# Splitting nearly all layer-1 tiles from unit 27 on, with more of the differences on GpSimd

## What was changed

A function gives for each unit how many tiles of each group have their difference on VectorE and how many on GpSimd. Up to unit 26 nothing differs. In units 27 to 29 it is 8 and 12 (all 20 tiles split), in unit 30 it is 6 and 12 (18 split), in unit 31 it is 8 and 9 (17 split). The weights of the plain tiles get their rounded and residual parts as well: one ScalarE copy at the end of unit 25 and one GpSimd subtraction at the start of unit 27, which TensorE waits for before that unit. Counters for the GpSimd differences and the freed product buffers are renumbered.

```diff
-DVE_LO = (2, 2, 2, 3)
-POOL_LO = (2, 2, 2, 1)
-SPLIT = tuple(a + b for a, b in zip(DVE_LO, POOL_LO))
-PLAIN = tuple(SI - n for n in SPLIT)
-REST = tuple(SI - n for n in DVE_LO)
-DMAX, LMAX, SMAX, RMAX = max(DVE_LO), max(POOL_LO), max(SPLIT), max(REST)
-NSPLIT, NPLAIN = sum(SPLIT), sum(PLAIN)
-S_AT = [sum(SPLIT[:t]) for t in range(TJ)]
-P_AT = [sum(PLAIN[:t]) for t in range(TJ)]
...
         w0_sb = sb("w0_sb", [PAIR0, TILES0, WIDE])
-        w1_sb = sb("w1_sb", [P, NPLAIN, WIDE])
-        w1_hi = sb("w1_hi", [P, NSPLIT, WIDE], f32r)
-        w1_lo = sb("w1_lo", [P, NSPLIT, WIDE], f32r)
+        w1_sb = sb("w1_sb", [P, TJ, WIDE])
+        w1_hi = sb("w1_hi", [P, TJ, SI, WIDE], f32r)
+        w1_lo = sb("w1_lo", [P, TJ, SI, WIDE], f32r)
...
             def make_plo(u, t):
-                n, k = TJ * u + t, pooled(u, t)
-                pool.wait_ge(phi_made, k + 1)
-                if k >= PLO_BUFS:
-                    pool.wait_ge(plo_used, k - PLO_BUFS + 1)
-                nc.gpsimd.tensor_tensor(z_plo[k % PLO_BUFS][:, 0:POOL_LO[t], :], zr[n % ZR_BUFS][:, 0:POOL_LO[t], :],
-                                        z_hi[n % HI_BUFS][:, DVE_LO[t]:SPLIT[t], :].bitcast(f32), ALU.subtract).then_inc(plo_made, 1)
+                n, d, m = TJ * u + t, DVE_LO[u][t], POOL_LO[u][t]
+                pool.wait_ge(phi_made, n + 1)
+                if n >= PLO_BUFS:
+                    pool.wait_ge(plo_used, n - PLO_BUFS + 1)
+                nc.gpsimd.tensor_tensor(z_plo[n % PLO_BUFS][:, 0:m, :], zr[n % ZR_BUFS][:, 0:m, :],
+                                        z_hi[n % HI_BUFS][:, d:d + m, :].bitcast(f32), ALU.subtract).then_inc(plo_made, 1)
 
...
             for u in range(UNITS):
+                if u == LATE:
+                    pool.wait_ge(w1_late_rounded, 1)
+                    nc.gpsimd.tensor_tensor(w1_lo[:, :, PLAIN_AT, :], w1_sb[:], w1_hi[:, :, PLAIN_AT, :].bitcast(f32), ALU.subtract).then_inc(w1_late_parted, 1)
                 for t in range(TJ):
-                    if t in POOLED:
-                        make_plo(u, t)
+                    make_plo(u, t)
...
             def relu1(u):
-                act.wait_ge(plo_used, NPOOLED * (u + 1))
+                act.wait_ge(plo_used, TJ * (u + 1))
...
             def round_phi(u, t):
                 n = TJ * u + t
                 act.wait_ge(zr_made, n + 1)
-                nc.scalar.activation(z_hi[n % HI_BUFS][:, DVE_LO[t]:SPLIT[t], :], zr[n % ZR_BUFS][:, 0:POOL_LO[t], :], ACT.Copy).then_inc(phi_made, 1)
+                nc.scalar.activation(z_hi[n % HI_BUFS][:, DVE_LO[u][t]:SPLIT[u][t], :], zr[n % ZR_BUFS][:, 0:POOL_LO[u][t], :], ACT.Copy).then_inc(phi_made, 1)
 
...
+                if u == LATE - 2:
+                    nc.scalar.activation(w1_hi[:, :, PLAIN_AT, :], w1_sb[:], ACT.Copy).then_inc(w1_late_rounded, 1)
...
             def make_products(u, t):
-                n, k = TJ * u + t, FACTOR_AT["hid", u, t]
+                n, k, d = TJ * u + t, FACTOR_AT["hid", u, t], DVE_LO[u][t]
                 dve.wait_ge(factor_moved, k + 1)
                 if n:
                     dve.wait_ge(lo_made, n)
-                nc.vector.tensor_tensor(zs[:, 0:DVE_LO[t], :], feat_rep[u % 2][:, 0:DVE_LO[t], :],
-                                        factor[k % 2][:].unsqueeze(1).broadcast_to([P, DVE_LO[t], U]), ALU.mult).then_inc(zs_made, 1)
+                nc.vector.tensor_tensor(zs[:, 0:d, :], feat_rep[u % 2][:, 0:d, :],
+                                        factor[k % 2][:].unsqueeze(1).broadcast_to([P, d, U]), ALU.mult).then_inc(zs_made, 1)
                 if n >= ZR_BUFS:
-                    dve.wait_ge(zr_used, n - ZR_BUFS + 1)
-                    dve.wait_ge(plo_made, pooled_to(n - ZR_BUFS))
-                nc.vector.tensor_tensor(zr[n % ZR_BUFS][:, 0:REST[t], :], feat_rep[u % 2][:, DVE_LO[t]:, :],
-                                        factor[k % 2][:].unsqueeze(1).broadcast_to([P, REST[t], U]), ALU.mult).then_inc(zr_made, 1)
+                    dve.wait_ge(zr_used, plain_to(n - ZR_BUFS))
+                    dve.wait_ge(plo_made, n - ZR_BUFS + 1)
+                nc.vector.tensor_tensor(zr[n % ZR_BUFS][:, 0:SI - d, :], feat_rep[u % 2][:, d:, :],
+                                        factor[k % 2][:].unsqueeze(1).broadcast_to([P, SI - d, U]), ALU.mult).then_inc(zr_made, 1)
 
             def make_lo(u, t):
-                n = TJ * u + t
+                n, d = TJ * u + t, DVE_LO[u][t]
                 dve.wait_ge(hi_made, n + 1)
                 if n >= LO_BUFS:
                     dve.wait_ge(lo_used, n - LO_BUFS + 1)
-                nc.vector.tensor_tensor(z_lo[n % LO_BUFS][:, 0:DVE_LO[t], :], zs[:, 0:DVE_LO[t], :],
-                                        z_hi[n % HI_BUFS][:, 0:DVE_LO[t], :].bitcast(f32), ALU.subtract).then_inc(lo_made, 1)
+                nc.vector.tensor_tensor(z_lo[n % LO_BUFS][:, 0:d, :], zs[:, 0:d, :],
+                                        z_hi[n % HI_BUFS][:, 0:d, :].bitcast(f32), ALU.subtract).then_inc(lo_made, 1)
...
             def pool_lo(u, t):
-                n, k = TJ * u + t, pooled(u, t)
-                pe.wait_ge(plo_made, k + 1)
-                for s in range(POOL_LO[t]):
-                    last = nc.tensor.matmul(cur1[:], w1_hi[:, S_AT[t] + DVE_LO[t] + s, :], z_plo[k % PLO_BUFS][:, s, :], start=False, stop=t == TJ - 1 and s == POOL_LO[t] - 1)
+                n, d, m = TJ * u + t, DVE_LO[u][t], POOL_LO[u][t]
+                pe.wait_ge(plo_made, n + 1)
+                for s in range(m):
+                    last = nc.tensor.matmul(cur1[:], w1_hi[:, t, d + s, :], z_plo[n % PLO_BUFS][:, s, :], start=False, stop=t == TJ - 1 and s == m - 1)
                 last.then_inc(plo_used, 1)
 
             def layer1(u):
                 for t in range(TJ):
-                    n = TJ * u + t
-                    pe.wait_ge(zr_made, n + 1)
+                    n, d, both = TJ * u + t, DVE_LO[u][t], SPLIT[u][t]
                     if t == 0 and u:
                         pe.wait_ge(act1_done, u)
-                    for s in range(PLAIN[t]):
-                        last = nc.tensor.matmul(cur1[:], w1_sb[:, P_AT[t] + s, :], zr[n % ZR_BUFS][:, POOL_LO[t] + s, :],
-                                                start=t == 0 and s == 0, stop=False)
-                    last.then_inc(zr_used, 1)
+                    if both < SI:
+                        pe.wait_ge(zr_made, n + 1)
+                        for s in range(both, SI):
+                            last = nc.tensor.matmul(cur1[:], w1_sb[:, t, :], zr[n % ZR_BUFS][:, s - d, :],
+                                                    start=t == 0 and s == both, stop=False)
+                        last.then_inc(zr_used, 1)
                     if u == UNITS - 1 and t == TJ - 1:
                         last_top0()
                     pe.wait_ge(hi_made, n + 1)
-                    for s in range(SPLIT[t]):
-                        if s == DVE_LO[t]:
-                            pe.wait_ge(phi_made, pooled(u, t) + 1)
-                        nc.tensor.matmul(cur1[:], w1_hi[:, S_AT[t] + s, :], z_hi[n % HI_BUFS][:, s, :], start=False, stop=False)
-                        last = nc.tensor.matmul(cur1[:], w1_lo[:, S_AT[t] + s, :], z_hi[n % HI_BUFS][:, s, :], start=False, stop=False)
+                    for s in range(both):
+                        if s == d:
+                            pe.wait_ge(phi_made, n + 1)
+                        nc.tensor.matmul(cur1[:], w1_hi[:, t, s, :], z_hi[n % HI_BUFS][:, s, :], start=t == 0 and both == SI and s == 0, stop=False)
+                        last = nc.tensor.matmul(cur1[:], w1_lo[:, t, s, :], z_hi[n % HI_BUFS][:, s, :], start=False, stop=False)
                     last.then_inc(hi_used, 1)
-                    if t - 1 in POOLED:
+                    if t:
                         pool_lo(u, t - 1)
                     pe.wait_ge(lo_made, n + 1)
-                    for s in range(DVE_LO[t]):
-                        last = nc.tensor.matmul(cur1[:], w1_hi[:, S_AT[t] + s, :], z_lo[n % LO_BUFS][:, s, :], start=False, stop=False)
+                    for s in range(d):
+                        last = nc.tensor.matmul(cur1[:], w1_hi[:, t, s, :], z_lo[n % LO_BUFS][:, s, :], start=False, stop=False)
                     last.then_inc(lo_used, 1)
                     if t == TJ - 1:
                         pool_lo(u, t)
...
+                if u == LATE:
+                    pe.wait_ge(w1_late_parted, 1)
```

More of the change, by code:

```diff
@@ L30, with lo_by @@
 GJ, TJ = 16, 4
-DVE_LO = (2, 2, 2, 3)
-POOL_LO = (2, 2, 2, 1)
-SPLIT = tuple(a + b for a, b in zip(DVE_LO, POOL_LO))
-PLAIN = tuple(SI - n for n in SPLIT)
-REST = tuple(SI - n for n in DVE_LO)
-DMAX, LMAX, SMAX, RMAX = max(DVE_LO), max(POOL_LO), max(SPLIT), max(REST)
-NSPLIT, NPLAIN = sum(SPLIT), sum(PLAIN)
-S_AT = [sum(SPLIT[:t]) for t in range(TJ)]
-P_AT = [sum(PLAIN[:t]) for t in range(TJ)]
-POOLED = [t for t in range(TJ) if POOL_LO[t]]
-NPOOLED = len(POOLED)
+LATE = UNITS - 5
+def lo_by(u):
```

(30 more changed lines are left out.)

## What the kernel has to compute

```python
# x0: [1024, 39, 16], rows gathered from 39 tables; relu after each layer
z0 = einsum('bid,bjd->bdij', x0, x0).reshape(B, D, 39 * 39)
cur0 = relu(einsum('bdk,kl->bld', z0, W0))          # 128 channels
next_h, direct0 = split(cur0, 2, axis=1)            # 64 and 64
z1 = einsum('bid,bjd->bdij', x0, next_h).reshape(B, D, 39 * 64)
cur1 = relu(einsum('bdk,kl->bld', z1, W1))          # layer 1
z = sum(concat([direct0, cur1], axis=1), axis=-1)
h = relu(concat([z, dense_ctx]) @ W_top1 + b_top1)
h = relu(h @ W_top2 + b_top2)
y = h @ W_top3
```

## The kernel as it stood

| what | value |
|---|---|
| time, median of 3 | 769.69 us (768.24 to 775.6) |
| profiled execution, its own time | 771.41 us |
| its span in the trace | 769.6 us |
| TensorE (PE) busy | 728.1 us, 95% |
| VectorE (DVE) busy | 690.8 us, 90% |
| GpSimd (POOL) busy | 575.8 us, 75% |
| ScalarE (ACT) busy | 408.2 us, 53% |
| chain that ended last | PE 72%, DVE 8%, POOL 6%, DMA 6%, issue 5%, ACT 2% |

### Profiler output for the unedited kernel

One profiled execution on the slowest core, in us unless ns is written; L12 is line 12 of the kernel. 1 busy time (PEld: TensorE's weight loads), 2 busy tenths in 40 slices (PEclk: granted clock), 3 DMA queues, 4 the chain that ended last, 5 costly groups with the idle time before them and its releaser, 6 DMA issues.

```text
span 769.6 us, 8009 instructions
## 1 busy us (share of the span) xinstructions
PE 728.1 (95%) x2574; PEld 461.8 (60%) x2574; DVE 690.8 (90%) x515; ACT 408.2 (53%) x570; POOL 575.8 (75%) x452
## 2 busy tenths in 40 slices
PE   0796899999999999999999999999999999999987
PEld 0343466556666666666666666666666666666755
DVE  2227899999999999999999999999999999999894
ACT  1013454656555656656555556556556566565563
POOL 6776688888878887888878887888878878543342
PEclk9999999999999999999999999999999999999999
DMA  5578898888878777898778777888878787875500
GB/s 127 125 184 185 189 221 203 221 203 215 188 162 198 194 186 177 191 215 210 175 170 193 192 190 173 208 214 192 177 173 195 187 189 182 214 204 124 129 2 0
DMA packets 101838, 136.21 MB, mean 177 GB/s; under 512 B 73147, under 2 KB 79726, under 8 KB 89732
## 3 DMA queue, kind: packets, MB, share of 16 engines
q1 hardware_dynamic: 91252, 131.75, 71.0%
q0 software_dynamic: 10240, 2.64, 3.8%
q10 hardware_dynamic: 304, 1.31, 0.7%
HBM read 127.46 MB, written 8.20 MB: 176 GB/s over the span
## 4 chain that ended last, share of the span: by engine, by line
PE 72%; DVE 8%; POOL 6%; DMA 6%; issue 5%; ACT 2%; SPq 0%; DVEq 0%; ACTq 0%
PE cur L554 12%; PE cur L555 12%; PE cur L525 11%; PE cur L545 11%; PE cur L528 8%; PE cur L561 7%; PE cur L535 6%; POOL emb L184 6%; DMA near<-x_dram 5%; DVE zr L468 3%; DVE zs L463 2%; DVE z_lo L476 2%; PE mlp_ps L582 2%; PE mlp_ps L590 1%; POOL z_plo L193 1%
## 5 line engine op out<-in xcount | busy, mean ns | idle before, releaser
L184 POOL DMA_INDIRECT emb<-table,ids_sb x320 | 304.6, 952 | 84.4 <-issue 69.4
L193 POOL TENSOR_TENSOR z_plo<-zr,z_hi 128x1024 fp32r<-128x1024 f32 (+1 forms) x128 | 271.0, 2117 | 98.8 <-ACT z_hi L328 67.0
L323 ACT ACTIVATE z_hi<-zs 128x1024 fp32r<-128x1024 f32 (+1 forms) x128 | 145.2, 1135 | 255.5 <-DVE zs L463 255.5
L554 PE MATMUL cur<-z_hi,w_hi 128*128 128x512 f32 x512 | 254.0, 496 | 0.0
L468 DVE TENSOR_TENSOR zr<-feat_rep,factor 128x1536 f32<-128x1536 f32 (+1 forms) x128 | 206.1, 1610 | 0.0
L555 PE MATMUL cur<-z_hi,w_lo 128*128 128x512 f32 x512 | 202.5, 396 | 0.0
L463 DVE TENSOR_TENSOR zs<-feat_rep,factor 128x1024 f32<-128x1024 f32 (+1 forms) x128 | 173.2, 1353 | 8.0 <-ACT factor L348 4.4
L476 DVE TENSOR_TENSOR z_lo<-zs,z_hi 128x1024 fp32r<-128x1024 f32 (+1 forms) x128 | 172.3, 1346 | 7.7 <-PE cur L561 6.5
L545 PE MATMUL cur<-zr,w_sb 128*128 128x512 f32 x256 | 131.7, 595 | 4.6 <-DVE zr L468 4.5
L328 ACT ACTIVATE z_hi<-zr 128x1024 fp32r<-128x1024 f32 (+1 forms) x128 | 121.3, 948 | 23.6 <-DVE zr L468 19.2
L525 PE MATMUL cur<-z,w_sb 117*128 117x512 f32 x256 | 119.3, 610 | 7.5 <-DVE z L449 7.5
(11 more groups left out here) (51 smaller groups left out, 355.1 us busy)
## 6 DMA issues: line engine op xcount, KB each, us to landing
feat_rep<-x_dram SPq DMA_DIRECT2D x32, 1280.0 KB, 8.7
hid_rep<-h_dram SPq DMA_DIRECT2D x31, 1024.0 KB, 12.8
near<-x_dram SPq DMA_DIRECT2D x32, 936.0 KB
own<-x_dram SPq DMA_DIRECT2D x32, 234.0 KB
hop<-x_dram SPq DMA_DIRECT2D x32, 234.0 KB
emb<-table,ids_sb POOLq DMA_INDIRECT x320
h_dram<-act SPq DMA_DIRECT2D x30, 128.0 KB, 4.4
x_dram<-emb SPq DMA_DIRECT2D x32, 80.0 KB
```

What stands on the lines that cost most here:

```text
L184: nc.gpsimd.indirect_dma_start(emb[q][:, g, :], None, table, bass.IndirectOffsetOnAxis(ids_sb[:, k:k + 1], 0)).then_inc(gathered[q], 16)
L193: nc.gpsimd.tensor_tensor(z_plo[k % PLO_BUFS][:, 0:POOL_LO[t], :], zr[n % ZR_BUFS][:, 0:POOL_LO[t], :], z_hi[n % HI_BUFS][:, DVE_LO[t]:SPL ...
L323: nc.scalar.activation(z_hi[n % HI_BUFS][:, 0:DVE_LO[t], :], zs[:, 0:DVE_LO[t], :], ACT.Copy).then_inc(hi_made, 1)
L554: nc.tensor.matmul(cur1[:], w1_hi[:, S_AT[t] + s, :], z_hi[n % HI_BUFS][:, s, :], start=False, stop=False)
```

## Timing with the edit

The edit hardly moved the run time (+0.5%).

The change made the kernel a little slower: 775.47 us median of 22 runs (771.1 to 778.6) against 771.62 us for the kernel before (22 runs, 767.57 to 775.7), a ratio of 1.005 with a 95% interval of 1.0034 to 1.0066. The profiled execution took 775.81 us, with a span of 774.0 us.

What follows compares the result with a forecast made beforehand. TensorE was taken to bound the kernel until 725.10 us, with VectorE almost as full, then ScalarE and VectorE in units 30 and 31. Gains of 1.9 + 0.2 = 2.1 us took 769.7 to 767.6 us, range 764.8 to 770.4.

Steps and rivals of the forecast that it cites:

- should find idle time on GpSimd: Extra weights' late preparation: GpSimd's subtraction, like ScalarE's rounding, was to fit in idle time; no cost was put in the sum.
- about 14 us of a unit of 21: GpSimd's load from its differences, at 1.2 us a tile, with its gathers over by then.
- Splitting a plain tile: On TensorE, three matmuls of 0.235 us (0.70 us) replace 0.86 us, saving 0.16 us a tile.
- 1.9 us for three units: Units 27 to 29: TensorE's saving from splitting 12 plain tiles, about 1.9 us.
- VectorE keeps pace: Units 27 to 29: VectorE loses one difference a unit, 0.6 us a tile, 1.8 us in all, matching TensorE's saving.
- a gain of 0.2 us: Units 30 and 31: VectorE spared four differences, about 2.4 us, against longer ScalarE roundings before factor copies; net 0.2 us.
- the longer rounding: Units 30 and 31: ScalarE's second rounding grows from 1.05 us to 1.5 us, with the next factor copy behind it.
- The way to the other side: Ends of units 27 to 30: TensorE waits 1.2 us each for three GpSimd differences, about 3.5 us; time 772.4 us.

## Looking back

### Why the prediction was wrong

The forecast was 767.6 us, 2.1 us faster; it became 3.85 us slower by the medians (771.62 to 775.47), and 2.9 us slower by the traces. Layer 0 of unit u + 2 runs at the head of unit u. The stretch from its start in unit 26 to the end, split at marks of the chain, in us:

| part | before | change | weights early | weights early, units 30, 31 as before |
|---|---|---|---|---|
| units 26 to 28, to the start of layer 0 in unit 29 | 64.56 | 66.92 | 64.61 | 64.58 |
| unit 29, to ScalarE's second rounding in unit 30 | 21.21 | 20.58 | 20.58 | 20.59 |
| unit 30, to the same rounding in unit 31 | 18.31 | 19.63 | 19.65 | 18.31 |
| unit 31, to the last plain tile | 13.16 | 13.10 | 13.08 | 13.17 |
| from there to the end | 12.54 | 12.49 | 12.46 | 12.56 |
| sum | 129.78 | 132.72 | 130.38 | 129.21 |

**The main cause is a wait that the forecast had priced at nothing.** TensorE may not begin unit 27 before GpSimd has made the residual weights of the tiles that used to be plain. The forecast said that this subtraction should find idle time on GpSimd, and gave no row for the place where it stands; what it had said of GpSimd, about 14 us of a unit of 21 and no gathers any more, holds for units 27 to 29. But the subtraction stands behind unit 26's work on GpSimd, and unit 26 is the last one with gathers. It ran at 663.53 us behind two gathers (661.31 and 662.57), and TensorE, done at 661.95, waited 2.92 us. With the weights made four units earlier the kernel took 771.55 us, 1.0003 of the time before (0.9983 to 1.0022), in place of 1.005. With the wait alone and no other tile split it took 775.38 us, 1.0052 of it. Both show the wait as the cause of the slowdown.

The trace of the kernel before had the price. Its last gather (first row, GpSimd's timeline) ends at 662.09 us, while TensorE is done with unit 26 at 660.51 (second row, the chain):

```profile
661.15 0.94 POOL L184 DMA_INDIRECT emb<-table,ids_sb  x1 [0.30 <-issue]
660.51 0.53 PE mlp_ps L597 x4
```

With 1.3 us for the subtraction of one 128x512 tile behind that gather, as GpSimd's 128x512 difference at 658.41 took, an estimate from these rows is 662.09 + 1.3 - 660.51 = 2.9 us of waiting.

**Splitting a plain tile does save TensorE 0.16 us**, as the forecast had it: units 27 and 29 are each 0.63 us shorter in the change (from one layer 0 to the next 20.87 us became 20.24, and 21.21 became 20.58). But the sum had 1.9 us for three units, and 0.6 us is what the end gets once the wait is out of the way (64.61 + 20.58 against 64.56 + 21.21).

**The second step that failed is that VectorE keeps pace.** It was busy for 24.08 us of 25 between 700 and 725 us and is spared one difference a unit, 0.6 us; but ScalarE rounds three tiles at a time now, 1.49 us for 1.05 or less, and its factor copy, which VectorE waits for, comes later. With the weights early, units 27 and 29 keep their 0.6 us each, but unit 28 takes 23.15 us where it took 22.46 before. At its start TensorE waits 0.40 us for VectorE's product of layer 0 and takes 0.26 us longer for the matmuls behind the wait, and at its end it waits 0.36 us, and takes 0.27 us longer, for three differences that it needs at once, 1.50 us of rounding and 3.53 of subtraction behind the last products. That is 1.3 us of the 1.9. In the change itself the pause had let VectorE get ahead, and the wait at the start of unit 28 is not there; so taking a pause of 2.92 us away gave only 2.34 us.

**Units 30 and 31 lost 1.26 us where a gain of 0.2 us was forecast.** All of it is in unit 30, 18.31 to 19.63 us. The forecast had counted the longer rounding (1.48 us for 1.05) in front of the factor copy, but not that GpSimd's 3.50 us stand in front of the unit's last matmuls, and that ScalarE's next rounding waits for the relu behind those. The unit's end became one chain, products 2.29, rounding 1.49, differences 3.50, matmuls 0.98. With units 30 and 31 put back as before, and the weights early, unit 30 took 18.31 us again and the kernel 769.99 us, 0.9984 of the time before (0.9967 to 1.0001).

**The way to the other side that the forecast had named**, waits of 1.2 us for the three differences in each of units 27 to 30, was real in two of the four: TensorE waited 0.36 us in unit 28 and 0.98 us in unit 30, 1.3 us in all. They are not the main cause: with the weights made early they were still there, and the kernel took 1.0003 of the time before (the stretch 130.38 us against 129.78). They do explain, with the wait for VectorE, why removing the pause gave no gain.

The traces account for 2.9 us. The medians of the change and of the kernel with early weights are 0.0047 apart, 3.6 us, and the traces say 2.3 us. A clock that falls behind the pause in some executions would fill the gap; it fell in two of four profiles, both of the kernel that had only the wait, and cost 1.6 and 3.0 us there. Whether it falls in the timed runs of the change is not shown: their mean granted clock is 0.994, against 0.995 with the weights early, too close to tell. The intervals alone, 1.2 and 1.5 us to either side, could cover the gap.

### What to carry to other kernels

Work that is done once, and that a busy engine will wait for, belongs long before its use: on an engine that works in order its price is the queue in front of it, read at the place where it is put and not from a later stage in which that engine happens to be idle. When two engines are both above 95% busy, shortening the work of one soon turns into waits for the other, and a third engine that feeds the second can use up what that one was spared. And a helper's longer piece is cheap in the middle of a stage and dear at its end, where the next stage waits for the last one.

### What the hardware showed

A single pause of 2.94 us on a TensorE that had not waited once in the 480 us before was followed in two of four profiles by a granted clock of 0.50 (1.2 GHz), for roughly 3 and 7 us from just before the pause was over; the eight f32 matmul instructions of layer 0 behind it took 4.82 and 6.14 us where they take 3.63 at the full clock. In the other two profiles the pause was as long, 2.92 and 2.93 us, and the clock stayed at 1.00.

The Trainium skill, "TensorE: Matmul & The Clock Gate", in "Part 1: The HAM clock gate (the "warmup" mystery)", says that a gate on the array's clock has only two settings, half and full rate, chosen by how busy the array has been of late. The trace agrees: 0.50 and 1.00 are the levels seen here, with values between them only in windows that hold a change.

VectorE was not slowed by a GpSimd subtraction beside it: in the kernel before, a two-tile operation of VectorE took 1.22 us at 731.69 us, beside a two-tile subtraction of GpSimd, and 1.22 us at 748.28 us, with GpSimd idle; in the kernel after, one took 1.22 us at 737.57 us, beside a three-tile subtraction. GpSimd's three-tile subtractions took 3.45 to 3.54 us; none of them ran without VectorE beside it, so what they take alone is not shown.
